# Output projection of an attention kernel in the two row halves of the array

## What was changed

The projection of a tile is done with rows 0 to 63 of the array into y_ps[0] and with rows 64 to 127 into y_ps[1], which is the weighing's bank o_ps. ScalarE copies the second part to y_part, VectorE adds the first part to x + bo, and GpSimd adds y_part. The weighing waits for both parts to be taken. In the last tiles of the kernel the two parts lie in the halves of s_ps. The store and the next load of x move to steps 5 and 6.

```diff
-    V_AT, Y_AT, X_AT = 3, 4, 5
+    V_AT, Y_AT, X_AT = 3, 5, 6
...
+        y_part = sb("y_part", [P, D], F32)
...
-        o_ps = ctx.enter_context(nc.psum_tensor("o_ps", [P, BANK], F32))
-        y_ps = ctx.enter_context(nc.psum_tensor("y_ps", [P, BANK], F32))
+        y_ps = [ctx.enter_context(nc.psum_tensor(f"y_ps{h}", [P, BANK], F32)) for h in range(2)]
+        o_ps = y_ps[1]
...
 # GpSimd
+            def add_y(b, t):
+                pool.wait_ge(y_parted, b * T + (t + 1))
+                wait_apart(pool, y_half_added, b * T + (t + 1), pool_passed)
+                nc.gpsimd.tensor_tensor(xy[:, t % 2], xy[:, t % 2], y_part[:, :], ALU.add).then_inc(y_added, 1)
+
             def batch(b, first, last):
                 for k in range(BT):
+                    for back, t in outs(k, first, 2):
+                        add_y(b - back, t)
                     if not first or k >= 1:
                         norm(b, k - 1)
                     for back, t in outs(k, first):
...
 # ScalarE
+            def part_y(b, t, y):
+
+                act.wait_ge(y_ready, b * T + (t + 1))
+                after(act, y_added, b * T + t)
+                nc.scalar.copy(y_part[:, :], y).then_inc(y_parted, 1)
+
             def batch(b, first, last):
                 for k in range(1, BT, 2):
+                    for back, t in outs(k, first, 1):
+                        part_y(b - back, t, y_ps[1][:, :])
...
 # VectorE
-            def add_y(b, t):
+            def add_half(b, t, y):
                 dve.wait_ge(y_ready, b * T + (t + 1))
                 dve.wait_ge(xbo_made, b * T + (t + 1))
-                nc.vector.tensor_tensor(xy[:, t % 2], y_ps[:, :], xy[:, t % 2], ALU.add).then_inc(y_added, 1)
+                nc.vector.tensor_tensor(xy[:, t % 2], y, xy[:, t % 2], ALU.add).then_inc(y_half_added, 1)
...
 # TensorE, weigh
-                    if not (isinstance(b, int) and b * US + u == 0):
-                        pe.wait_ge(o_lo_made, b * US + u)
+                    after(pe, o_lo_made, b * US + u)
+                    for taken in (y_half_added, y_parted):
+                        after(pe, taken, min(b * T + u - 4, (B - 1) * T + 2))
...
-            def project_out(b, t):
+            def project_out(b, t, y, c):
+
                 toks = slice(t * P, (t + 1) * P)
-                pe.wait_ge(o_lo_made, b * US + PAIRS * (t // 4 + 1))
-                if b * T + t > 0:
-                    pe.wait_ge(y_added, b * T + t)
+                pe.wait_ge(o_lo_made, b * US + PAIRS * (t // 4) + c + 1)
+                for n, (l, r) in enumerate(((oT_hi, Wo_hi), (oT_hi, Wo_lo), (oT_lo, Wo_hi))):
+                    for h in range(2):
+                        rows = slice(h * HD, (h + 1) * HD)
+                        mm = pe.matmul(y[h], l[rows, c, toks], r[rows, c, :],
+                                       start=(c == 0 and n == 0), stop=(c == PAIRS - 1 and n == 2))
+                if c == PAIRS - 1:
+                    mm.then_inc(y_ready, 1)
...
                     for back, t in outs(k, first):
-                        project_out(b - back, t)
+                        for taken in (y_half_added, y_parted):
+                            after(pe, taken, (b - back) * T + t)
+                        after(pe, o_lo_made, b * US + k // UT - 1)
+                        for c in range(PAIRS):
+                            project_out(b - back, t, (y_ps[0][:, :], y_ps[1][:, :]), c)
```

More of the change, by code:

```diff
@@ L526, in attend_stage @@
         y_ready = sem("y_ready")
+        y_parted = sem("y_parted")
+        y_half_added = sem("y_half_added")
         y_added = sem("y_added")
@@ L541, in outs, with score_halves @@
             return []
+        def score_halves(t):
+            return [s_ps[t % 2][:, cols] for _, cols in halves()]
         def every_batch(eng, batch, flush):
@@ L621, in flush @@
                     add_bo(b - 1, t)
+                    add_y(b - 1, t)
             every_batch(pool, batch, flush)
@@ L656, in flush @@
             def flush(b):
+                part_y(b - 1, 2, score_halves(2)[1])
                 o_high(b, -2)
@@ L659, in flush @@
                     keep_half(b, k)
+                    if k == 1 - LAG:
+                        part_y(b - 1, 3, score_halves(3)[1])
                 o_high(b, -1)
+                for t in range(4, T):
+                    part_y(b - 1, t, score_halves(t)[1])
             every_batch(act, batch, flush)
@@ L704, in batch @@
                     for back, t in outs(k, first, 1):
-                        add_y(b - back, t)
+                        add_half(b - back, t, y_ps[0][:, :])
                     take_low(b, k)
@@ L714, in flush @@
                     if k + LAG < 2:
-                        add_y(b - 1, k + LAG + 2)
+                        add_half(b - 1, k + LAG + 2, score_halves(k)[0])
                     if k == 1 - LAG:
@@ L719, in flush @@
                 for t in range(4, T):
-                    add_y(b - 1, t)
+                    add_half(b - 1, t, score_halves(t)[0])
             every_batch(dve, batch, flush)
@@ L768, in weigh, with project_late @@
                     mm.then_inc(weighed, 1)
-            def project_out(b, t):
+            def project_out(b, t, y, c):
                 toks = slice(t * P, (t + 1) * P)
-                pe.wait_ge(o_lo_made, b * US + PAIRS * (t // 4 + 1))
-                if b * T + t > 0:
-                    pe.wait_ge(y_added, b * T + t)
+                pe.wait_ge(o_lo_made, b * US + PAIRS * (t // 4) + c + 1)
[6 more added lines that the diff above has]
+                    mm.then_inc(y_ready, 1)
+            def project_late(b, t):
+                if t < 4:
+                    pe.wait_ge(masked, B * BT)
+                else:
+                    for taken in (y_half_added, y_parted):
+                        pe.wait_ge(taken, b * T + t - 1)
                 for c in range(PAIRS):
[L776 to L779, removed]
+                    project_out(b, t, score_halves(t), c)
             def batch(b, first, last):
@@ L801, in flush @@
                     if k + LAG < 2:
-                        project_out(b - 1, k + LAG + 2)
+                        project_late(b - 1, k + LAG + 2)
                     if k + LAG < len(late):
@@ L807, in flush @@
                 for t in range(4, T):
-                    project_out(b - 1, t)
+                    project_late(b - 1, t)
             every_batch(pe, batch, flush)
```

## The computation

```python
# x: (16, 1024, 512) f32; adj: (1024, 1024) of 0 and 1; 8 heads of 64
h = jnp.maximum(_layernorm(x, axis=-1), 0.0)
q = (h @ Wq + bq).reshape(b, n, H, HD)          # k and v likewise
scores = jnp.einsum('bqhd,bkhd->bhqk', q, k) / jnp.sqrt(jnp.float32(HD))
scores = scores + (1.0 - adj)[None, None, :, :] * -1000000000.0
attn = jax.nn.softmax(scores, axis=-1)
out = jnp.einsum('bhqk,bkhd->bqhd', attn, v).reshape(b, n, d)
return x + out @ Wo + bo
```

## Baseline

| quantity | before |
|---|---|
| median of 3 runs | 3804.04 us |
| the profiled execution's own time | 3804.41 us |
| its span | 3802.6 us |
| granted TensorE clock, share of full | 0.999 |
| TensorE (PE) busy | 3754.3 us, 99% |
| VectorE (DVE) busy | 2548.9 us, 67% |
| ScalarE (ACT) busy | 2178.2 us, 57% |
| GpSimd (POOL) busy | 1315.4 us, 35% |
| projection, share of the chain that ended last | 10% |

### One profiled run, no edit

One profiled execution on the slowest core, in us unless ns is written; L12 is line 12 of the kernel. 1 busy time (PEld: TensorE's weight loads), 2 busy tenths in 40 slices (PEclk: granted clock), 3 DMA queues, 4 the chain that ended last, 5 costly groups with the idle time before them and its releaser, 6 DMA issues.

```text
span 3802.6 us, 85989 instructions
## 1 busy us (share of the span) xinstructions
PE 3754.3 (99%) x33280; PEld 2601.8 (68%) x33280; DVE 2548.9 (67%) x5124; ACT 2178.2 (57%) x3607; POOL 1315.4 (35%) x1158
## 2 busy tenths in 40 slices
PE   7999999999999999999999999999999999999998
PEld 6888888888875666666666666666666666666665
DVE  5344433433428777777777777777777777777775
ACT  3232232232317777776777677767777677767774
POOL 0000000000004544545445445454454545444544
PEclk9999999999999999999999999999999999999999
DMA  6544544445445555555555555555555555555553
GB/s 238 188 188 160 204 181 171 190 174 188 188 166 154 153 154 153 159 152 153 158 151 159 153 149 162 149 157 153 153 159 150 154 157 151 160 152 150 160 150 97
DMA packets 295022, 617.84 MB, mean 162 GB/s; under 512 B 29200, under 2 KB 61968, under 8 KB 294672
## 3 DMA queue, kind: packets, MB, share of 16 engines
q1 hardware_dynamic: 294672, 613.01, 52.3%
HBM read 411.57 MB, written 201.33 MB: 161 GB/s over the span
## 4 chain that ended last, share of the span: by engine, by line
PE 69%; DVE 0%; DMA 0%; issue 0%; ACT 0%; DVEq 0%; SPq 0%
PE o_ps L765 25%; PE s_ps L736 19%; PE t_ps L750 15%; PE y_ps L777 10%; DMA k_hl<-qk_scratch 0%; DVE probs L672 0%; DVE pT L683 0%; DVE xy L696 0%; DVE oT_lo L690 0%; DVE low L672 0%; ACT oT_hi L645 0%; DVE recip L678 0%; DVEq L60 0%; SPq L60 0%
## 5 line engine op out<-in xcount | busy, mean ns | idle before, releaser
L604 POOL TENSOR_SCALAR probs<-probs,recip 128x1024 f32<-128x1024 f32 x1024 | 1153.7, 1127 | 2458.8 <-DVE recip L678 2458.8
L672 DVE CUSTOM_DVE_ANT_0 probs<-s_ps,mask 128x1024 f32<-128x1024 f32 x1024 | 1246.6, 1217 | 59.2 <-PE s_ps L736 59.1
L630 ACT ACTIVATE probs<-probs,low 128x1024 f32<-128x1024 f32 x1024 | 1182.3, 1155 | 98.4 <-DVE low L672 98.4
L636 ACT COPY pT<-t_ps 128x512 f32<-128x512 f32 x1024 | 601.7, 588 | 659.9 <-PE t_ps L750 649.5
L765 PE MATMUL o_ps<-pT,v_sb 128*64 128x512 f32 x4096 | 963.1, 602 | 0.9 <-DVE pT L683 0.9
L683 DVE COPY pT<-t_ps 128x512 f32<-128x512 f32 x1024 | 698.2, 682 | 393.2 <-PE t_ps L750 378.2
L750 PEld LDWEIGHTS t_ps<-ident,probs 64*128 64x128 f32 x16384 | 636.9, 138 | 429.3 <-issue 364.5
L750 PE MATMUL t_ps<-ident,probs 64*128 64x64 f32 x16384 | 704.7, 225 | 10.7 <-DVE pT L683 10.6
L736 PE MATMUL s_ps<-k_hl,q_hh 64*128 64x512 f32 x4096 | 687.4, 411 | 5.5 <-PEq L94 4.2
L765 PEld LDWEIGHTS o_ps<-pT,v_sb 128*64 128x64 f32 x4096 | 260.4, 136 | 393.3 <-issue 367.6
L363 DVE SCALAR_TENSOR_TENSOR lo_out<-qk_ps,bqk,hi_out 128x1024 fp32r<-128x1024 f32 x128 | 164.4, 1284 | 434.6 <-ACT hi_out L274 434.6
(11 more groups left out here) (60 smaller groups left out, 3874.7 us busy)
## 6 DMA issues: line engine op xcount, KB each, us to landing
k_hl<-qk_scratch SPq DMA_DIRECT2D x512, 256.0 KB, 4.2
qk_scratch<-hi_out SPq DMA_DIRECT2D x128, 512.0 KB, 2.6
qk_scratch<-lo_out SPq DMA_DIRECT2D x128, 512.0 KB, 2.6
q_hh<-qk_scratch SPq DMA_DIRECT2D x256, 256.0 KB, 4.0
q_ll<-qk_scratch SPq DMA_DIRECT2D x256, 256.0 KB, 4.2
v_sb<-v_scratch SPq DMA_DIRECT2D x128, 512.0 KB, 4.9
v_scratch<-v_out SPq DMA_DIRECT2D x64, 512.0 KB, 2.9
xy<-in_x SPq DMA_DIRECT2D x128, 256.0 KB, 2.7
```

Of the source, the lines that this page charges most:

```text
L604: nc.gpsimd.tensor_scalar(probs[:, j, :], probs[:, j, :], recip[:, j:j + 1], 1.0, ALU.mult, ALU.mult).then_inc(normed, 1)
L630: nc.scalar.activation(probs[:, j, :], probs[:, j, :], ACT.Exp, bias=low[:, j:j + 1], scale=-1.0, accum_out=total[:, j:j + 1]).then_inc(ex ...
L636: nc.scalar.copy(pT[:, slot, hd, :, (2 * qt + 1) * HD:(2 * qt + 2) * HD], t_ps[1][:, :].rearrange("p (t n) -> p t n", t=T)).then_inc(kept[ ...
L672: nc.vector.tensor_tensor_reduce(probs[:, j, :], s_ps[k % 2][:, :], mask[:, qt, :], 1.0, 3.0e38, ALU.add, ALU.min, low[:, j:j + 1]).then_i ...
```

## Measured

Slower: a run takes 1.9% more time than it did.

The changed kernel takes 3877.09 us (median of 4 runs, 3875.61 to 3879.25) against 3804.23 us for the kernel before (4 runs): a ratio of 1.019, 95% interval 1.0177 to 1.0203. It is slower by 72.9 us.

What follows compares the result with a forecast made beforehand. The prediction took TensorE to bound the attention stage, busy 99% of the span. A weighing 0.45 us later over 128 tiles adds 58 us, the last tiles nothing, to 3804.23 us: forecast 3862 us, range 3840 to 3884.

Steps and rivals of the forecast that it cites:

- Main cause: At the weighing of step 4: it must wait for VectorE's late addition and starts 0.45 us later a tile, 58 us altogether.
- The chain doesn't follow the projection: Before VectorE's addition: the chain hangs on scores made before the projection, so the wait swallows any gain of the halves.
- ScalarE has time for its copy: Right after the projection: ScalarE stands idle there and has time to copy the second half; no size given.
- the signal from the addition to the weighing: Between VectorE's addition, ending at 2023.10, and the weighing: 0.12 us, so the weighing starts at 2023.22.
- Two smaller terms: Attention stage and kernel end: 0.45 us counted over 128 tiles; the last tiles, with two buffers and an appended addition, nothing.
- The half rows: In the projection on TensorE: twelve half-row pairs cost at most 2.96 us a tile, or some 0.1 us less; now 2.95.
- the case without the wait: At the weighing: the wait never binds, row-switch edges save 0.1 to 0.15 us a tile, about 3788 us; chance faster 0.10.

## Review

### Why the prediction was right in its direction, and which term it sized wrong

**Main cause, right.** The prediction said that the change puts a deadline on TensorE's path: the weighing needs the bank that holds the second half's sums, both halves must be taken first, and VectorE's addition of the first half comes late because GpSimd's bias addition stands behind a normalisation. That is the cause of the 72.9 us: in each of the 122 units that have such a tile the weighing starts 0.58 us later than before, which is 71 us. With the bias addition one step earlier and all else of the change kept, the kernel took 3772.31 us, 105 us less than the changed kernel. The kernel before took 3860.2 us, against 3804.3 us, when only this wait of the weighing for VectorE's addition was put into it. Most of the rest is a second wait behind that one, told below.

**The chain doesn't follow the projection, right.** The prediction said that a shorter projection couldn't hasten the addition, as the chain hangs on scores made earlier. From the start of step 1 of a unit to the end of VectorE's addition it is 8.44 us before and 8.43 us after. So the 0.28 us that the half rows save in each tile were waited away in full, and the loss counts from the old schedule: the weighing starts 8.69 us after step 1 in place of 8.11.

**ScalarE has time for its copy, right.** ScalarE's copy of the second half ran from 2019.81 to 2020.40, long before the weighing at 2023.00. The trace of the changed kernel names another ScalarE copy, one into pT, as what ended TensorE's wait; the time fell when only the order of TensorE's two waits was turned, so that label is not the cause.

**The step that was mis-sized: the signal from the addition to the weighing.** The prediction took 0.12 us, as it had seen between GpSimd and VectorE, and got 0.45 us a tile and 58 us. In the kernel before with the wait for the addition alone put in, the trace shows 0.14 us; in the changed kernel it is 0.26 us. TensorE has two waits in a row there, for the addition and then for the copy, and the second costs 0.11 us even though it was met long ago: with the order turned round, so that the late condition is waited for last, the gap fell to 0.15 us and the time to 3863.63 us. Over the 122 units that is (3877.09 - 3863.63) / 122 = 0.11 us. This is most of the distance from the forecast 3862 us to the measured 3877.09 us. The Trainium skill, in Perfetto Trace Analysis, section Identifying Dependency Chains, says that an instruction that waits for several engines may have further wait instructions put in front of it; the two orders of the waits here, 0.26 against 0.15 us, agree with waits that are taken one behind the other.

**Two smaller terms.** The prediction counted 128 tiles, but the last 6 don't stand in front of such a weighing; at 0.45 us that is 2.7 us too much. It put the last tiles at nothing. In the profiled execution the end of the kernel was 2.3 us longer, but 1.7 us of that are one weighing at a lower clock. In the execution of the changed kernel with the two waits turned round, where that weighing took 7.09 us at a granted clock of 1.00, the end took 26.8 us against 26.4 us before: the last tiles themselves cost some 0.4 us.

**The half rows, right in sign and too small.** The prediction gave at most 2.96 us for a tile, perhaps 0.1 us less, and priced the case without the wait at about 3788 us, by 0.1 to 0.15 us a tile. The projection itself went from 2.95 to 2.84 us, but the transposes on both sides gained too: from their start to the projection 0.58 became 0.46 us, and from the transposes behind it to the scores 0.52 became 0.47 us. Together that is 0.28 us, and the changed kernel with the bias addition early, where TensorE doesn't wait, took 3772.31 us. Where it shows is in the weight loads. In the kernel before, the first weight load of the projection and its first matmul start together, at 2017.24, and so again behind it, where the load of the transposes comes after a pause and their first matmul starts at 2020.19:

```profile
2017.24 0.19 PEld L777 LDWEIGHTS y_ps<-Wo_hi,oT_hi 128*128 128x128 f32 x1
...
2020.18 0.58 PEld L750 LDWEIGHTS t_ps<-ident,probs 64*128 64x128 f32 x16 [0.35 <-issue]
```

In the changed kernel, where the rows stay halved, the load for the transposes runs ahead of their first matmul, at 2019.61, by 0.23 us:

```profile
2019.38 0.75 PEld L778 LDWEIGHTS t_ps<-ident,probs 64*128 64x128 f32 x16
```

The Trainium skill, in TensorEngine Tiling (Array Packing), section Tiling Modes, says that a change of the tiling mode, and not of the tile alone, drains TensorE; the pause of 0.35 us behind the full-row projection agrees with that. Most of the 0.11 us within the projection lies at this back edge: from the start of its last matmul to the transposes it is 0.32 us before (from 2019.87) and 0.23 us in the changed kernel (from 2019.38). At the front edge, 0.58 against 0.46 us, the first weight load leads its matmul by only 0.03 us in the changed kernel (2016.74 to 2016.77); what makes that edge shorter isn't shown.

### What to carry to other kernels

Before two uses share a PSUM bank (a part of the memory that TensorE's sums go to), lay out from the trace when the last reader of the first is done and when the second wants the bank: an engine that was far off the critical path becomes part of it, with everything that stands ahead of it in its own program order. Where such a chain binds, look for an operation in it that depends on nothing new (here a bias that could be added at any time) and move it up; that turned a loss of 1.9% into a gain of 0.8%. And of several waits in a row put the one that is met last at the end; here that was worth 13.5 us.

### What the runs showed of the hardware

A wait on TensorE that had long been met cost 0.11 us when it stood behind the one that bound. Where TensorE stayed in half rows from the projection to the transposes, their weight load ran 0.23 us ahead of their first matmul; behind the full-row projection it came after a pause of 0.35 us. A full-row projection between half-row stages took 0.28 us more at its two edges and in itself than the one in half rows (4.05 against 3.77 us), although it streams the same number of columns.

In the last tiles the weighing of 32 matmuls took 8.78 us in the profiled execution of the changed kernel, against 7.09 us before. The stretch of its first 2.3 us in the changed kernel, with the granted clock as the third number from the end:

```profile
3847.68:3850.00 2.32, 2.32 (x8) 0.97 (x10) 0.00 (x0) 0.00 (x0) 0.55 (x1) 0.63 0.19 57
```

and in the kernel before:

```profile
3776.25:3778.50 2.25, 2.25 (x12) 0.97 (x14) 0.00 (x0) 0.00 (x0) 0.14 (x1) 1.00 0.39 124
```

The clock fell to a mean of 0.63 there, between its two levels of 1.2 and 2.4 GHz. This is not tied to the change. The same weighing, first in the kernel before with only the bias addition earlier, then in the changed kernel with only the order of the two waits turned:

```profile
3775.69 8.78 PE L765 MATMUL o_ps<-pT,v_sb 128*64 128x512 f32 x32 [0.88 <-DVE pT L683]
```

```profile
3835.22 7.09 PE L794 MATMUL y_ps<-pT,v_sb 128*64 128x512 f32 x32 [0.83 <-DVE pT L711]
```

The clock fell in the first of these (a mean of 0.69 in the first 2.3 us) and not in the second (1.00). TensorE had waited twice just before in all four executions: 1.43 and 0.87 us in the kernel before, 1.43 and 0.88 us with the earlier bias addition, 1.58 and 0.84 us in the changed kernel, 1.58 and 0.83 us with the waits turned. So with nearly the same waits the clock fell in one execution and not in another; what decides it stays open. These 1.7 us are most of the 2.3 us by which the end of the changed kernel is longer in its profile.
